# A language-model tower: the first expert chunk ahead of the transpose of the router's weights, and weight loads issued three steps later

## What was changed

The offset of step WT0 0 goes from -1.19 to 3.21, which puts it behind M0 0: the list then reads R0 (0,2), R0 (0,3), F4b 2, F3c 3, M0 0, WT0 0, M0 1. SyncE's queue issues the load of chunk t + 4 at step t, from step 3 on, where it issued that of chunk t + 7 from step 0 on; the first seven loads stay with WT0 0. The other offsets have the same values as before and are only written on other lines, which the diff leaves out.

```diff
 NHID, NWB, NGATE = 8, 7, 3
+LEAD = 3
...
-    ('L3', (0, 0)): -1.9, ('V', 3): 0.76, ('Q', 3): -1.07, ('W', (3, 1)): 1.71, ('WT0', 1): 0.13, ('Q', 2): -1.48,
...
-    ('A2c', 3): 0.05, ('F4b', 1): 0.1, ('R0', (0, 2)): 1.92, ('F4b', 2): 0.07, ('A1e', 1): 0.04, ('F4a', 1): -0.2,
-    ('S', 1): -1.25, ('A2c', 2): 0.17, ('L3', (2, 2)): 0.95, ('WT0', 0): -1.19, ('A2a', 3): -0.23, ('F0e', 1): -0.73,
...
+    ('WT0', 0): 3.2100000000000004,
...
-                elif step == "M0" and g + NWB < MIXES:
-                    if g + NWB == 2 * NCH:
+                elif step == "M0" and NWB <= g - LEAD + NWB < MIXES:
+                    c = g - LEAD + NWB
+                    if c == 2 * NCH:
                         sp.wait_ge(weights_out[1], 16)
-                    load_weights(g + NWB)
+                    load_weights(c)
```

More of the change, by code:

```diff
@@ L231 @@
 }
-MOVED = {
[27 rows of a table removed]
-}
+MOVED = {('R0',
+    (1, 0)): 0.85,
+    ('F3c', 2): 1.88,
+    ('R1',
+    (0, 1)): 1.2,
+    ('M1e', 0): 4.86,
+    ('L2',
+    (1, 2)): 1.97,
+    ('F3c', 3): 5.24,
+    ('Y3', 3): 0.9,
+    ('A1a', 0): 0.29,
+    ('A1a', 2): -1.01,
+    ('F4e', 3): 1.36,
+    ('A2c', 0): 0.39,
+    ('M1c', 2): -0.68,
+    ('Q', 0): 0.4,
+    ('A1c', 3): -0.22,
+    ('F0a', 2): 0.89,
+    ('F3c', 1): 1.68,
+    ('A1e', 2): 1.38,
+    ('MC', 0): 0.84,
+    ('E', 0): -0.64,
+    ('M1c', 3): 0.01,
+    ('L1',
+    (0, 0)): -3.79,
+    ('L1',
+    (2, 0)): -0.02,
+    ('S', 0): 2.65,
+    ('L3',
+    (1, 1)): 1.38,
+    ('A1e', 0): 0.8,
+    ('Z', 0): -0.97,
+    ('A1b', 2): 0.26,
+    ('R1',
+    (1, 0)): 0.35,
+    ('L2',
+    (0, 1)): -0.75,
+    ('L1',
+    (0, 1)): -2.55,
+    ('L3',
+    (0, 1)): 0.92,
+    ('M1b', 1): 1.23,
+    ('R0',
+    (0, 3)): 1.81,
+    ('L1',
+    (1, 1)): -1.04,
+    ('F4b', 0): -1.04,
+    ('F3b', 2): 0.79,
+    ('W',
+    (1, 1)): 1.54,
+    ('L1',
+    (3, 0)): 3.55,
+    ('Y4', 0): -0.26,
+    ('A2b', 3): -0.45,
+    ('F0b', 3): 1.35,
+    ('A2c', 1): 0.03,
+    ('L2',
+    (2, 0)): 0.6,
+    ('F1a', 3): 1.03,
+    ('F0c', 2): -6.14,
+    ('S', 2): -1.45,
+    ('L3',
+    (1, 0)): 1.23,
+    ('S', 3): -0.45,
+    ('F0c', 1): -2.55,
+    ('L2',
+    (3, 2)): 3.7,
+    ('W',
+    (0, 1)): 1.2,
+    ('R1',
+    (2, 3)): 5.87,
+    ('A2b', 1): -2.22,
+    ('R1',
+    (2, 0)): -0.07,
+    ('Y2', 1): -0.66,
+    ('M1a', 1): -1.03,
+    ('R1',
+    (0, 2)): 0.93,
+    ('M1x', 2): 0.15,
+    ('L2',
+    (0, 0)): 0.61,
+    ('M1x', 3): 0.24,
+    ('A2c', 3): 0.05,
+    ('F4b', 1): 0.1,
+    ('R0',
+    (0, 2)): 1.92,
+    ('F4b', 2): 0.07,
+    ('A1e', 1): 0.04,
+    ('F4a', 1): -0.2,
+    ('S', 1): -1.25,
+    ('A2c', 2): 0.17,
+    ('L3',
+    (2, 2)): 0.95,
+    ('WT0', 0): 3.2100000000000004,
+    ('A2a', 3): -0.23,
+    ('F0e', 1): -0.73,
+    ('F1a', 1): 1.54,
+    ('L3',
+    (2, 1)): 1.94,
+    ('W',
+    (3, 0)): 0.16,
+    ('A1d', 3): 0.22,
+    ('A2a', 2): 1.05,
+    ('L3',
+    (0, 0)): -1.9,
+    ('V', 3): 0.76,
+    ('Q', 3): -1.07,
+    ('W',
+    (3, 1)): 1.71,
+    ('WT0', 1): 0.13,
+    ('Q', 2): -1.48,
+    ('A1d', 2): -0.2,
+    ('F0a', 1): -0.04,
+    ('M1b', 2): 0.26,
+    ('E', 2): -0.64,
+    ('M1c', 1): -0.16,
+    ('A1c', 0): 0.21,
+    ('L2',
+    (2, 2)): -0.26,
+    ('F0d', 3): -0.53,
+    ('F3b', 1): -0.06,
+    ('W',
+    (3, 2)): 1.85,
+    ('F1b', 0): 1.17,
+    ('Z', 2): 2.16,
+    ('MF', 1): 4.88,
+    ('F0e', 0): 1.67,
+    ('F4a', 3): 1.32,
+    ('R1',
+    (2, 2)): 4.73,
+    ('Y3', 0): -1.15,
+    ('F4b', 3): -0.66,
+    ('F0b', 0): 3.52,
+    ('F1b', 2): -0.78,
+    ('M1d', 0): -0.04,
+    ('R1',
+    (1, 1)): -0.92,
+    ('Y2', 0): -0.09,
+    ('M1e', 1): -0.27,
+    ('V', 0): 0.85,
+    ('M1b', 3): 0.89,
+    ('R1',
+    (2, 1)): 3.69,
+    ('F4e', 0): 0.1,
+    ('V', 2): 0.68,
+    ('R1',
+    (1, 3)): 0.94,
+    ('W',
+    (2, 2)): -1.17,
+    ('R0',
+    (1, 3)): -0.31,
+    ('E', 1): -1.16,
+    ('A1b', 0): -0.38,
+    ('W',
+    (2, 1)): 0.27,
+    ('F0c', 0): -0.65,
+    ('L3',
+    (3, 1)): 1.72,
+    ('L2',
+    (3, 0)): -4.34,
+    ('L2',
+    (2, 1)): -0.02,
+    ('L1',
+    (1, 2)): 0.45,
+    ('L1',
+    (3, 2)): 0.67,
+    ('Y4', 1): 0.01,
+    ('W',
+    (0, 2)): -0.18,
+    ('MF', 3): 0.37,
+    ('V', 1): 0.36,
+    ('Y3', 1): 1.49,
+    ('F0d', 1): -1.06,
+    ('R1',
+    (0, 3)): -0.16,
+    ('Z', 3): 0.64,
+    ('F0e', 2): -0.43,
+    ('MF', 2): 0.36,
+    ('Z', 1): 3.59,
+    ('L1',
+    (3, 1)): 0.72,
+    ('M1x', 0): 0.59,
+    ('W',
+    (1, 0)): -0.01,
+    ('F0a', 3): -0.04,
+    ('A1b', 3): -0.26,
+    ('A2a', 0): 0.38,
+    ('W',
+    (2, 0)): -2.73,
+    ('E', 3): 0.46,
+    ('F1a', 2): -0.04,
+    ('F0d', 0): -0.32,
+    ('R0',
+    (0, 0)): -0.48}
```

## The computation

```python
flat = _rmsnorm(x, ln2_w).reshape(-1, Cx)
probs = jax.nn.softmax(flat @ router_w.T, axis=-1)
tp, ti = jax.lax.top_k(probs, TOPK)                      # TOPK = 2 of NE = 8
tp = tp / (jnp.sum(tp, axis=-1, keepdims=True) + 1e-09)
weights = jnp.sum(tp[..., None] * jax.nn.one_hot(ti, NE, dtype=flat.dtype), axis=1)
out = jnp.zeros_like(flat)
for e in range(NE):
    hh = jax.nn.silu(flat @ w1[e].T) * (flat @ w3[e].T)  # 170 hidden channels
    out = out + weights[:, e:e + 1] * (hh @ w2[e].T)
```

## Where the time went without the edit

| what | before |
| --- | --- |
| time, median of 3 runs | 270.92 us |
| the profiled execution's own time | 268.27 us |
| its span in the trace | 266.5 us |
| tensor engine (PE) busy | 216.1 us, 81% |
| VectorE (DVE) busy | 157.2 us, 59% |
| GpSimd (POOL) busy | 127.9 us, 48% |
| ScalarE (ACT) busy | 118.8 us, 45% |
| chain that ended last | PE 47%, DVE 29%, ACT 10%, issue 7%, POOL 5% |

### One profiled run, no edit

How to read it: one execution, slowest core, us unless ns; L and a number is a source line. 1 busy time by engine, 2 the same in 40 slices (tenths; PEclk the granted TensorE clock), 3 DMA queues, 4 the chain that set the end, 5 groups by cost and what they waited for, 6 DMA issues and landing times.

```text
span 266.5 us, 4880 instructions
## 1 busy us (share of the span) xinstructions
PE 216.1 (81%) x1715; PEld 140.3 (53%) x1715; DVE 157.2 (59%) x416; ACT 118.8 (45%) x263; POOL 127.9 (48%) x209
## 2 busy tenths in 40 slices
PE   1667699895788788398987988999778879898995
PEld 1454356453576566285633655566444356555654
DVE  4755784576296753833489643644436547664595
ACT  3309151350426635243463347444282656474530
POOL 8076000885425122048756793998828722005440
PEclk9999999998999999659999999999999999999999
DMA  6900200000000000039533362445300000000012
GB/s 169 358 0 4 83 0 2 1 1 2 0 2 2 2 4 0 0 125 262 169 120 105 121 175 83 143 145 167 120 22 0 0 2 0 1 2 1 0 22 59
DMA packets 10995, 16.51 MB, mean 62 GB/s; under 512 B 3926, under 2 KB 4443, under 8 KB 10843
## 3 DMA queue, kind: packets, MB, share of 16 engines
q1 hardware_dynamic: 10670, 15.99, 19.7%
q10 hardware_dynamic: 301, 0.21, 0.3%
HBM read 15.60 MB, written 0.59 MB: 61 GB/s over the span
## 4 chain that ended last, share of the span: by engine, by line
PE 47%; DVE 29%; ACT 10%; issue 7%; POOL 5%; DMA 1%; DVEq 0%; ACTq 0%; POOLq 0%
PE bank L1440 41%; DVE arena L1371 3%; DVE smax L1331 3%; ACT later L971 2%; DVE arena L1064 2%; ACT arena L944 2%; ACT k_pad L995 2%; PE bank L1569 2%; DVE ynorm L1199 1%; POOL ninv L717 1%; DVE ncen L1188 1%; POOL inv L682 1%; POOL arena L775 1%; DMA tok_w<-tokw 1%; DVE x L1385 1%
## 5 line engine op out<-in xcount | busy, mean ns | idle before, releaser
L1371 DVE TENSOR_TENSOR arena<-bank,later 128x512 f32<-128x512 f32 x44 | 29.9, 690 | 31.6 <-ACT later L971 28.1
L775 POOL TENSOR_TENSOR arena<-arena,later 128x256 f32<-128x256 f32 x52 | 37.6, 754 | 12.5 <-DVE arena L1371 11.5
L1440 PE MATMUL bank<-xT,w_h 128*128 128x512 f32 x88 | 39.3, 447 | 3.6 <-ACT later L971 2.4
L715 POOL TENSOR_SCALAR nve<-nss 128x4 f32<-128x4 f32 x16 | 3.2, 201 | 70.6 <-DVE nss L1194 70.4
L1440 PE MATMUL bank<-xT,w_l 128*128 128x512 f32 x88 | 35.8, 407 | 0.0
L971 ACT ACTIVATE later<-bank 128x512 f32<-128x512 f32 x44 | 25.5, 595 | 18.7 <-PE bank L1440 18.4
L1440 PE MATMUL bank<-ident_b 128*128 128x512 bf16 x111 | 30.4, 403 | 1.0 <-DVE ynorm L1400 0.6
L775 POOL TENSOR_TENSOR arena<-arena,shared 128x256 f32<-128x256 f32 x36 | 26.0, 749 | 9.3 <-DVE arena L1371 9.3
L1440 PEld LDWEIGHTS bank<-xT,w_h 128*128 128x128 f32 x88 | 17.4, 198 | 15.5 <-issue 8.6
L1440 PE MATMUL bank<-arena,w_sb 128*64 128x256 f32 x176 | 24.3, 393 | 0.6 <-POOL arena L775 0.5
L1440 PEld LDWEIGHTS bank<-xT,w_l 128*128 128x128 f32 x88 | 17.3, 197 | 2.6
(11 more groups left out here) (315 smaller groups left out, 473.1 us busy)
## 6 DMA issues: line engine op xcount, KB each, us to landing
later<-route_weights SPq DMA_DIRECT2D x20, 256.0 KB, 3.6
shared<-route_weights SPq DMA_DIRECT2D x12, 256.0 KB
later<-w SPq DMA_DIRECT2D x1, 1408.0 KB, 7.8
arena<-x_row SPq DMA_DIRECT2D x4, 256.0 KB, 4.7
later<-route_weights SPq DMA_DIRECT2D x10, 84.0 KB
shared<-route_weights SPq DMA_DIRECT2D x10, 84.0 KB
mix_w<-mixw SPq DMA_DIRECT2D x1, 598.5 KB, 9.1
w_sb<-w SPq DMA_DIRECT2D x1, 512.0 KB, 3.4
```

Source lines behind the costliest of these rows:

```text
L775: ins = pool.tensor_tensor(hid[c % NHID][:, 256 * k:256 * k + 256], hid[c % NHID][:, 256 * k:256 * k + 256], wb[c % NWB][:, 256 * k:256 * ...
L1371: tt(hid[g % NHID], at(("u3", g))[:], gate[g % NGATE], ALU.mult).then_inc(s.hid_ok, 1)
L1440: return pe.matmul(o, l, r, start=start, stop=True, skip_group_check=True)
```

## Expected

The tensor engine was taken to set the pace after the first w2 multiplication, so its 1.7 us delay would all reach the end: 270.92 + 1.7 = 272.6 us. Predicted 272.5 us, range 270.5 to 274.8.

## On the chip

Slower: a run takes 2.9% more time than it did.

The changed kernel takes 279.32 us (median of 4 runs, 275.77 to 280.00) against 271.37 us for the kernel before, timed beside it (270.83 to 273.01). The ratio is 1.029, 95% interval 1.023 to 1.035: slower by 8 us, where 1.6 us were forecast. The ratios in this document leave out executions more than 1.5% above the fastest one of the same kernel, so they can differ a little from the ratio of the medians.

What follows compares the result with a forecast made beforehand.

Steps and rivals of the forecast that it cites:

- A stall of nearly 3 us might drop the clock again and cost more.: At PE's wait before the first w2 multiplication: a possible extra cost from a lower clock, given no size in the sum.
- The idle 2 us of PE are filled, the first chunk starts 1.4 us earlier, the transpose of the router's weights is 2.2 us late.: On PE: group 2's logits run from 111.55 us, the first chunk from 113.25, the transpose at 115.1 instead of 112.88.
- GpSimd starts 2.2 us later, the w2 multiplication 1.7 us later.: Behind the transpose: GpSimd starts at about 120.75 us, second chunk ready at 123.75, w2 multiplication at 123.8 instead of 122.05.
- The 1.4 us by which PE is ahead are worth nothing.: On PE before the first w2 multiplication: its 1.4 us lead is useless, as it stops there until 123.8 us.
- The later issue of the loads costs nothing.: In the load queue: issuing three steps later is free, as each load waits for the same product in the same order.
- The rival, an earlier return of the clock that softens the delay.: At the first chunk: full clock returns before it, transpose only 1.2 us late, 0.7 us at the end, 271.6 us or less.

## Afterwards

### Why the prediction was wrong

The forecast was 272.5 us, slower by 1.6; the kernel takes 279.3 us, slower by 8. The direction was right and the path too, but two terms were too small: the late w2 multiplication cost about 3.0 us where 1.7 were forecast, and the fall of the clock behind it 4.3 us where the sum had nothing.

- **The main cause.** The first w2 multiplication waits for GpSimd's products, which come too late. PE stands idle for 4.0 us, and right behind that its clock falls from 1.00 to 0.50 for 10.2 us (128.2 to 138.4). Around the change the kernel loses 7.2 us (7.4 in a second trace). With 16 filler matmuls in the wait, the products as late as ever, the clock stayed up and the loss was 3.0 us, the time 273.9 instead of 277.2 us: by the traces the clock is 4.3 of the 7.3 us, by the medians 3.3 us. With that multiplication one step later in PE's order, so that it had other work, the loss there was 0.2 us and the time 272.5 us, 0.8% above the kernel before: the rest is mostly the wait itself. The late products alone weren't free: in that kernel a subtraction of the router on VectorE took 1.78 instead of 0.73 us beside a GpSimd that was working off its backlog, so the whole loss came to 1.2 us a few microseconds later.
- **"A stall of nearly 3 us might drop the clock again and cost more."** This is the step that failed: it was left out of the sum as a chance, and it is the largest term, 4.3 us. The trace of the kernel before could have warned more strongly: from 108 to 112 us PE was busy for 1.40 of 4 us, and its clock over that stretch was 0.59, so this kernel had already lost its clock once where PE waited between short pieces of work. The Trainium skill describes the pattern ("TensorE: Matmul & The Clock Gate", section "HAM oscillation — how this bites in real kernels"): waits between bursts of matmuls throttle the engine, and the next burst starts at the low clock. The trace agrees in part: the clock was 0.52 from 128 to 132 us, behind the wait, but the first 0.9 us of the burst still ran at 1.00.
- **The idle 2 us of PE are filled, the first chunk starts 1.4 us earlier, the transpose of the router's weights is 2.2 us late.** All hold, after the 2.36 us are taken off by which this execution was late beforehand: 1.41 and 2.25 us.
- **GpSimd starts 2.2 us later, the w2 multiplication 1.7 us later.** Both too small: 3.24 and 2.86 us. About 1 us of that is the loads: from the loads' first issue to the first product it took 4.04 us instead of 3.04. The forecast took their time as fixed, and only 0.5 us lay between the second chunk's product and its use in the kernel before. In the five other traces of kernels with the transpose moved this time was 3.97 to 4.99 us, and 3.14 us in the one with the later loads alone.
- **The 1.4 us by which PE is ahead are worth nothing.** Holds: PE came to the w2 multiplication earlier and waited for longer, 4.0 us, not "nearly 3".
- **The later issue of the loads costs nothing.** Nearly holds: alone it took 271.6 against 270.4 us, slower by 0.2 to 1.2% by the interval, with 0.3 us lost in this stretch.
- **The rival, an earlier return of the clock that softens the delay.** It didn't come in the changed kernel, whose first half-clock stretch lasted 10.2 us as before. With the transpose placed between the logits and the first chunk it came in one trace, 3 us earlier, and not in the other, so it isn't tied to that order. Where it came it didn't help: PE stood at the same wait (3.4 us), the clock fell again, and that kernel took 276.8 us.

What stays open: why the first loads take longer in the kernels with the transpose moved. In five of the six traces of them a 16 KB transfer of the instruction queue falls 1.2 to 2.2 us behind the first load, against 6.8 and 7.0 us in the two traces where it wasn't moved; but in the sixth it came 3.4 us ahead of the loads, and they took 3.97 us all the same. Nothing was run to take it apart. Open too is which of the short half-clock stretches far from the change belong to it: the kernel before, too, ranges from 268.5 to 274.3 us.

### What to carry to other kernels

When work is moved into an idle gap ahead of the head of a long chain (here transpose, store, load, product), ask how late the chain's end is where the same engine needs it, with the real slack there: the work moved forward only makes the wait longer. Price a new wait of PE of a few microseconds with the clock behind it, not as a chance beside the sum: here the clock cost more than the wait. Where the chain can't be earlier, move its consumer one step back, or fill the wait; here the first regained all but 1.2 of the 7.3 us lost around the change, the second 4.3 of them.

### What the runs showed of the hardware

In the changed kernel the clock didn't fall during PE's idle 4.0 us but 0.9 us after them (1.1 us in the second trace), and then stayed at half for 10.2 us although PE was busy for 4.00 of 4 us from 132 to 136. So the work that pays is not the work that waited. With the transpose between the logits and the first chunk it fell at 124.1, 2.3 us into the wait of 3.4 us. In seven of the eight traces the half-clock stretch near the router's end lasted 10.2 us too, in the kernel with the transpose between the logits and the first chunk and no fillers 6.8 us.

The same VectorE subtraction (128x64) took 0.22 us with GpSimd idle, 0.72 or 0.73 us beside GpSimd's products in seven traces, and 1.78 us in the one where GpSimd had worked for 12 us without a break.
